# Attention in three parts: two units alone, four between the expert products, two beside the final gathers

## The chip, the cores and the metric

The kernel runs on the 8 cores of one Trainium2 chip. Each core computes one sequence of 2048 tokens by itself; nothing is exchanged between cores. The time of a run is that of the slowest core, in device microseconds, and the figure quoted is the median of three runs.

## The reference

For each of 8 sequences `x` (2048 x 1024, float32), with `xn` the layer norm of `x`, the result is `x + attention(xn) + ffn(xn)`. The second branch has its own residual, so `xn` itself is added too.

```
attention: c_q, c_kv, k_r = three small projections of xn (32 wide each)
           8 heads of 128+32: softmax(q k^T * scale) v, then W_O and b_O
ffn:       scores = xn @ router_w.T / temp; gates = 3 Sinkhorn rounds over (tokens, 8 experts)
           each token takes its 2 best experts e:
           expert e: (relu(xn @ wg[e]) * (xn @ wp[e])) @ wo[e]      (1024 -> 2048 -> 1024)
           ffn = xn + weighted sum of the two
```

## The kernel before, in words

The engines' instruction streams are written out by hand, one function per engine (`block.sync`, `gpsimd`, `tensor`, `vector`, `scalar`), and are ordered by semaphores. Each stream runs strictly in the order in which it is written.

**Stages.** First, x is loaded, normalised, transposed and projected. Then come attention units 0 to 3 (`UA`), then the 8 experts, and then attention units 4 to 7 (`UB`) together with the final sum.

**An attention unit** is 512 queries by four heads: `u // 2` chooses the queries and `u % 2` the heads. Queries are projected by `q_proj` (L575), which VectorE copies out (L1040). Then there are 16 key tiles `kt`, numbered `n = 16*u + kt` over all units. For each one TensorE does two score pairs (`scores`, L585 and L587: 64 rows of the array each, side by side), ScalarE does one exponential per pair over 128x1024 (L1282), and TensorE sums values and denominators (`values`, L600: 8 matmuls, each on 32 columns of the array, four side by side). At the end of a unit `finish_unit` on VectorE copies both sums, takes the reciprocal (L1050), and writes the normalised result `un` (L1054). `gate_steps` puts the router's Sinkhorn rounds and the token lists into units 0 and 1. `out_weights` (three steps, `WPOS`) multiplies W_O with the value weights, in units 2 and 3.

**An expert** takes at most 544 tokens, gathered by the lists. In its up products each of 16 tiles `ft` has 16 matmuls for G and 16 for P (L727, 272 columns each). ScalarE does relu of G (L1312), and VectorE multiplies by P (L1145). The down product has 5 row tiles of 32 matmuls (L740). ScalarE copies each out (L1322), and SP stores it to `out_rows`. Beside the down tiles, TensorE transposes the next expert's rows (`x_tile`, L709), and VectorE copies them (L1361). GpSimd (POOL) issues the weight loads (12 buffers `ring`, refilled as they fall free) and the gathers.

**The final sum** of row tile i (16 of them) is `combine(i)` on VectorE: two multiply-adds of gathered expert rows (L1061, L1064) and one addition of the attention output (L1068), which `out_proj` (L611, L613) makes in PSUM. POOL gathers the rows (L425, two gathers of 512 KB) into one of 2 buffers and scales x (L431). SP loads x into one of 4 buffers and stores y from it, so a buffer is refilled only after its y has landed (L301 to L310). `OPOS` places tiles 0 to 11 in units 4 to 7, three key tiles apart and then six; tiles 12 to 15 need unit 7 and stand at the end.

PSUM is four slots of two banks. Attention uses slots 0 to 2 in turn and slot 3 for the sums of `values`; the experts use all four in turn (`take`, `mtake`).

Of the kernel before, what the change touches and what calls it, by code (L numbers as in the profile page):

```python
# [8 lines left out]
F32 = mybir.dt.float32  # L9
# [3 lines left out]
AF = mybir.ActivationFunctionType  # L13
# [3 lines left out]
D = 1024  # L17
# [22 lines left out]
              "xr0", "xr1", "xr2", "xr3", "g0", "g1", "y0", "y1", "y2", "y3"]  # L40
# [4 lines left out]
                "v_h", "v_x", "v_cb", "v_y", "v_zf", "v_wc", "v_rt", "v_ob", "v_ls", "p_mv", "p_wm", "v_tk", "v_rs", "s_tr", "v_fl", "v_fl2", "t_zf",  # L45
# [30 lines left out]
WPOS = {36: 0, 44: 1, 52: 2}  # L76
# [3 lines left out]
OPOS = {}  # L80
for _i in range(8):
    OPOS[64 + 6 + 3 * _i] = _i
for _i in range(8, 12):
    OPOS[96 + 4 + 6 * (_i - 8)] = _i


def att_uses(units):

    uses = [("Q", units[0])]
    for u in units:  # L90
        for kt in range(16):
            n = 16 * u + kt
            for n2 in (2 * n, 2 * n + 1):
                uses.append(("S", n2))
                for nm, it in gate_steps(n2):
                    if nm[0] == "P":
                        uses.append((nm, it))
                    if nm in ("RK", "LS"):
                        uses.append((nm, 0))
            if n in WPOS:  # L100
                uses.append(("W", WPOS[n]))
            if kt == 8 and u + 1 in units:
                uses.append(("Q", u + 1))
            if n in OPOS:
                uses.append(("O", OPOS[n]))
    if units[-1] == 7:
        uses += [("O", i) for i in range(12, 16)]
    return uses


def att_freed(use):

    k, i = use
    if k == "Q":
        return "v_q", i + 1
    if k == "S":
        return "s_ex", i + 1
    if k == "P1":
# [11 lines left out]
    return "v_y", i + 1  # L130


def moe_uses():

    uses = [("X", 0, j) for j in range(5)]
    for e in range(E):
        for ft in range(16):
            uses += [("G", e, ft), ("P", e, ft)]
        for j in range(5):
            uses.append(("O", e, j))  # L140
            if e + 1 < E:
                uses.append(("X", e + 1, j))
    return uses


def moe_freed(use):
    k, e, i = use
    if k == "X":
        return "v_x", 5 * e + i + 1
    if k == "G":  # L150
        return "s_relu", 16 * e + i + 1
    if k == "P":
        return "v_h", 16 * e + i + 1
    return "s_ov", 5 * e + i + 1


def build_nc(T):
    NT = T // 128
    NB = T // 512
    UA, UB = [0, 1, 2, 3], [4, 5, 6, 7]  # L160
    USES_A, USES_B, USES_M = att_uses(UA), att_uses(UB), moe_uses()
    POS_A = {u: i for i, u in enumerate(USES_A)}
    POS_B = {u: i for i, u in enumerate(USES_B)}
    POS_M = {u: i for i, u in enumerate(USES_M)}
# [15 lines left out]
    with contextlib.ExitStack() as stack:  # L180
# [47 lines left out]
        xb = ring[:, 0:2, :].rearrange("p a b -> p (a b)").bitcast(F32).rearrange("p (s d) -> p s d", s=4)  # L228
        gb = ring[:, 2:4, :].rearrange("p a b -> p (a b)").bitcast(F32).rearrange("p (s k d) -> p s k d", s=2, k=2)
# [41 lines left out]
        def _(q):  # L271
# [16 lines left out]
            for e in range(E):  # L288
                for j in range(5):
# [7 lines left out]
            for i in range(NT):  # L297
                if i == 0:
                    q.wait_ge(m["t_o"], 5 * E)
                if i >= 4:  # L300
                    q.wait_ge(m["v_y"], i - 3)  # L301
                    q.dma_start(out=dy[(i - 4) * 128:(i - 3) * 128, :], in_=xb[:, i % 4, :]).then_inc(
                        m["y%d" % (i % 4)], 16)
                    q.wait_ge(m["y%d" % (i % 4)], 16 * (i // 4))
                q.dma_start(out=xb[:, i % 4, :], in_=dx[i * 128:(i + 1) * 128, :]).then_inc(m["xr%d" % (i % 4)], 16)
            for i in range(NT - 4, NT):
                q.wait_ge(m["v_y"], i + 1)
                q.dma_start(out=dy[i * 128:(i + 1) * 128, :], in_=xb[:, i % 4, :]).then_inc(m["y%d" % (i % 4)], 16)
            for s in range(4):
                q.wait_ge(m["y%d" % s], 16 * (NT // 4))  # L310
# [31 lines left out]
        def _(g):  # L342
# [45 lines left out]
            load_w(0, 6)  # L388

# [16 lines left out]
            load_w(0, 7)  # L406
# [10 lines left out]

            g.wait_ge(m["v_t"], 29)
            for s in range(3):
                g.wait_ge(m["o%d" % s], 16 * len(range(s, 5 * E, 3)))  # L420
            for i in range(NT):
                if i >= 2:
                    g.wait_ge(m["v_cb"], 2 * (i - 1))
                for k in range(2):
                    g.indirect_dma_start(out=gb[:, i % 2, k, :], out_offset=None, in_=dor,  # L425
                                         in_offset=bass.IndirectOffsetOnAxis(ap=S["sl"][:, k, i:i + 1], axis=0)
                                         ).then_inc(m["g%d" % (i % 2)], 16)
                g.wait_ge(m["xr%d" % (i % 4)], 16 * (i // 4 + 1))
                if i == 0:
                    g.wait_ge(m["v_rs"], 1)  # L430
# [979 lines left out]
```

## Time and profile before

| | us |
|---|---|
| median of three runs | 1207.96 (1206.09 to 1208.86) |
| the profiled execution's own time | 1212.09 |
| its span, on core 7, the slowest | 1210.5 |
| spans of the other seven cores | 1195.1 to 1200.4 |
| TensorE matmul busy | 1052.2 (87%) |
| ScalarE busy | 401.4 (33%) |
| VectorE busy | 308.8 (26%) |
| POOL busy | 171.8 (14%) |

The shares are means over stages that differ much, so the table says only which engine works most. PE is TensorE, PEld its weight loads, ACT ScalarE, DVE VectorE, SP the engine that issues plain transfers. PEclk is TensorE's granted clock as a share of 2.4 GHz. Times in the trace count from the span's start. All rows below are of core 7.

### The profile page before, as it was taken

Reading aid. Unit: us, or ns where it says so; the run is one execution under the profiler, and the core shown is the slowest. Engines: PE = TensorE matmul, PEld = TensorE weight load, DVE = VectorE, ACT = ScalarE, POOL = GpSimd, SP = SyncE. Lnnn points to the kernel's source line nnn. Section 1 sums busy time; section 2 is a strip of 40 time slices with the busy share of each in tenths; the row PEclk is TensorE's granted clock in tenths of the full one; section 3 lists DMA queues with packets and bytes.
Section 4 is the critical chain, followed back from the end, with each engine's and each line's share of the span. In section 5 each row is a group of like instructions: output and inputs, shape, how many; then the busy total and the mean of one; then the engine's idle time right before and its main releaser. Section 6 shows DMA issues by size and latency. Waiting matters only on the chain.

```text
span 1210.5 us, 19451 instructions; the slowest of 8 cores (1195.1 to 1210.5 us)
## 1 busy us (share of the span) xinstructions
PE 1052.2 (87%) x7758; PEld 631.2 (52%) x7758; DVE 308.8 (26%) x506; ACT 401.4 (33%) x487; POOL 171.8 (14%) x195
## 2 busy tenths in 40 slices
PE   5866677699999999999999999999999998777554
PEld 2421122487488478568658747847856863211110
DVE  5635422311011011111102101201111200664425
ACT  3757698311111111111111111111111113869660
POOL 0011200110111021021021011102100002441202
PEclk8867799899999999999999999999999998989885
DMA  9997433229989998998997998899789104775324
GB/s 271 229 152 111 81 61 53 55 34 144 196 158 143 200 179 134 150 182 147 153 190 139 142 201 160 140 190 188 136 156 177 36 24 157 233 254 173 123 86 143
DMA packets 74386, 177.98 MB, mean 147 GB/s; under 512 B 4879, under 2 KB 5135, under 8 KB 74255
## 3 DMA queue, kind: packets, MB, share of 16 engines
q0 software_dynamic: 59648, 128.75, 61.7%
q1 hardware_dynamic: 14640, 47.87, 11.2%
q8 instruction: 67, 1.10, 0.3%
q14 instruction: 31, 0.25, 0.1%
HBM read 249.25 MB, written 30.41 MB: 231 GB/s over the span
## 4 chain that ended last, share of the span: by engine, by line
PE 75%; ACT 8%; DVE 8%; issue 5%; DMA 2%; POOL 0%; DVEq 0%; SPq 0%; ACTq 0%; POOLq 0%
PE psum L727 40%; PE psum L740 23%; ACT s_Eb L1282 7%; PE psum L600 4%; PE psum L585 4%; DVE s_rz L1050 1%; DMA s_ring<-out_rows,s_sl 1%; PE psum L709 1%; DVE s_bst L873 1%; DMA s_ring<-x 1%; DVE s_ring L1064 1%; DVE s_ring L1061 1%; PE psum L611 1%; PE psum L511 1%; DVE s_ost L1018 1%
## 5 line engine op out<-in xcount | busy, mean ns | idle before, releaser
L727 PE MATMUL psum<-s_xT,s_ring 128*128 128x272 bf16 x4096 | 480.5, 280 | 12.1 <-issue 5.1
L727 PEld LDWEIGHTS psum<-s_xT,s_ring 128*128 128x128 bf16 x4096 | 400.8, 98 | 90.2 <-issue 15.5
L740 PE MATMUL psum<-s_ring,s_moe 128*128 128x512 bf16 (+1 forms) x1280 | 282.3, 379 | 0.0
L1282 ACT ACTIVATE s_Eb<-psum 128x1024 bf16<-128x1024 f32 x256 | 240.5, 1069 | 63.9 <-PE psum L587 62.5
L1312 ACT ACTIVATE s_rl<-psum 128x544 bf16<-128x544 f32 x128 | 79.9, 624 | 408.8 <-PE psum L727 356.9
L740 PEld LDWEIGHTS psum<-s_ring,s_moe 128*128 128x128 bf16 (+1 forms) x1280 | 123.5, 98 | 143.7 <-issue 0.4
L1145 DVE TENSOR_TENSOR s_moe<-s_rl,psum 128x544 bf16<-128x544 bf16 x128 | 92.4, 722 | 402.9 <-PE psum L727 351.7
L1322 ACT ACTIVATE s_ost<-psum 128x1024 f32<-128x1024 f32 (+1 forms) x40 | 40.9, 1022 | 268.1 <-PE psum L740 268.1
L585 PE MATMUL psum<-s_qt,s_P 64*128 64x512 bf16 x256 | 98.1, 422 | 27.0 <-DVE s_ring L1068 15.8
L587 PE MATMUL psum<-s_qt,s_kk 64*128 64x512 bf16 x256 | 99.5, 427 | 0.0
L600 PE MATMUL psum<-s_Eb,s_ckt 128*32 128x512 bf16 x512 | 56.6, 427 | 45.0 <-ACT s_Eb L1282 30.1
L1361 DVE COPY s_xT<-psum 128x1024 bf16<-128x1024 bf16 (+1 forms) x40 | 24.1, 611 | 235.9 <-PE psum L709 235.9
L357 POOL DMA_DIRECT2D s_ring<-wg x32 | 24.6, 773 | 401.6 <-PE psum L727 351.1
L585 PEld LDWEIGHTS psum<-s_qt,s_P 64*128 64x128 bf16 x256 | 21.3, 95 | 110.2 <-issue 110.0
L367 POOL DMA_DIRECT2D s_ring<-wexp x32 | 23.8, 747 | 288.2 <-PE psum L740 226.3
L425 POOL DMA_INDIRECT s_ring<-out_rows,s_sl x32 | 33.2, 1038 | 215.3 <-DVE s_ring L1064 111.8
L600 PEld LDWEIGHTS psum<-s_Eb,s_ckt 128*32 128x32 bf16 x512 | 15.5, 94 | 91.0 <-issue 90.4
L600 PE MATMUL psum<-s_Eb,s_cb 128*32 128x512 bf16 x512 | 56.7, 423 | 0.0
L375 POOL DMA_INDIRECT s_moe<-xn_rows,s_lst x40 | 38.5, 963 | 51.4 <-PE psum L709 28.9
L611 PE MATMUL psum<-s_wpr,s_un 128*128 128x512 bf16 x64 | 23.5, 455 | 12.9 <-DVE s_un L1054 7.8
L709 PEld LDWEIGHTS psum<-s_cb,s_moe 128*128 128x128 bf16 (+1 forms) x320 | 25.0, 148 | 14.3 <-issue 8.8
L709 PE MATMUL psum<-s_cb,s_moe 128*128 128x128 bf16 (+1 forms) x320 | 25.9, 222 | 5.3 <-DVE s_xT L1361 5.3
(167 smaller groups left out, 458.1 us busy)
## 6 DMA issues: line engine op xcount, KB each, us to landing
s_ring<-wg POOLq DMA_DIRECT2D x32, 1024.0 KB, 14.3
s_ring<-wp POOLq DMA_DIRECT2D x32, 1024.0 KB, 26.1
s_ring<-wexp POOLq DMA_DIRECT2D x32, 1024.0 KB, 20.8
s_ring<-x SPq DMA_DIRECT2D x32, 512.0 KB, 7.7
out_rows<-s_ost SPq DMA_DIRECT2D x32, 512.0 KB
y<-s_ring SPq DMA_DIRECT2D x16, 512.0 KB, 5.3
xn_rows<-s_moe SPq DMA_DIRECT2D x16, 256.0 KB, 7.5
s_ring<-wo_attn POOLq DMA_DIRECT2D x1, 2048.0 KB, 17.8
```

The source lines that it names most:

```text
L375: g.indirect_dma_start(out=xsb[0:r, j, :], out_offset=None, in_=dxn, in_offset=bass.IndirectOffsetOnAxis(ap=S["lst"][0:r, 5 * e + j:5 * e ...
L585: t.matmul(bank(2 * k), S["P96"][0:64, kt * 128:(kt + 1) * 128], S["qt"][0:64, u % 2, p, :], start=True, stop=True)
L587: t.matmul(bank(2 * k + 1), S["kk2"][64:128, kt * 128:(kt + 1) * 128], S["qt"][64:128, u % 2, p, :], start=True, stop=True).then_inc(m["t_ ...
L600: mm = t.matmul(pb[32 * j:32 * j + 32, b * 512:(b + 1) * 512], w, S["Eb"][:, (2 * n + j // 2) % 6, (j % 2) * 512:(j % 2 + 1) * 512], start ...
L611: t.matmul(o, S["un"][:, gg, i * 128:(i + 1) * 128], S["wpr"][:, gg, dh * 512:(dh + 1) * 512], start=(gg == 0), stop=False)
L709: mm = t.transpose(bankb(2 * k)[:, c * 128:c * 128 + r], xsb[0:r, j, c:D:8], S["eyeb"][0:r, 0:r])
L727: mm = t.matmul(bank(2 * k + th, HC), wt[:, c % 4, (ft % 8) * 128:(ft % 8 + 1) * 128], S["xT"][:, c, th * HC:(th + 1) * HC], start=(c == 0 ...
L740: mm = t.matmul(pb[0:r, (2 * k + dh) * 512:(2 * k + dh + 1) * 512], hT[:, f, j * 128:j * 128 + r], wt[:, f % 4, dh * 512:(dh + 1) * 512], ...
L1145: v.tensor_tensor(hT[:, ft, :].rearrange("p (a b) -> p a b", a=2), S["rl"][:, n % 2, :].rearrange("p (a b) -> p a b", a=2), slot(k).rearra ...
L1282: s.activation(out=S["Eb"][:, n2 % 6, :], in_=slot(k), func=AF.Exp, scale=SC).then_inc(m["s_ex"], 1)
L1312: s.activation(out=S["rl"][:, n % 2, :].rearrange("p (a b) -> p a b", a=2), in_=slot(k).rearrange("p (a b) -> p a b", a=2)[:, :, 0:HC], fu ...
L1322: s.activation(out=S["ost"][0:r, n % 3, :], in_=slot(k)[0:r, :], func=AF.Copy).then_inc(m["s_ov"], 1)
```

## The change

Units 0 and 1 stay alone at the start (`UA`). Units 2, 3, 4 and 5 go into the up products of experts 0, 2, 4 and 6 (`UNIT_OF`): in each `ft` a score pair follows G and another follows P, then `values` of the key tile before. There, G and P share PSUM slots 0 and 1, scores have slot 2, and the sums slot 3. Units 6 and 7 stay after the experts (`UB`). `plan()` works out the slot of every use and which use it waits for.

`out_weights` moves into unit 1. The projection of a unit's queries moves into the down product before it. Buffer 7 of expert 0's weights is loaded earlier. All 16 tiles of x are loaded during expert 7 into buffers 0 to 7 of `ring`, and POOL scales them before it waits for the expert rows. Gathers have 4 buffers. `combine` is split: `add_projection(i)` and, two key tiles later, `add_rows(i)`; for tiles 12 to 15 the rows come first. Tiles 0 to 11 stand two key tiles apart. SP only stores y.

```diff
-WPOS = {36: 0, 44: 1, 52: 2}
+WPOS = {21: 0, 26: 1, 29: 2}
...
+UA = [0, 1]
+UNIT_OF = {0: 2, 2: 3, 4: 4, 6: 5}
+UB = [6, 7]
+OPOS = {97 + 2 * _i: _i for _i in range(12)}
+def next_unit(e):
+    if e + 1 == E:
+        return UB[0]
+    return UNIT_OF.get(e + 1)
+def plan():
+    where, before, last, order = {}, {}, {}, [0, 1, 2, 3]
+    def use(u, allowed):
+        k = [x for x in order if x in allowed][0]
+        order.remove(k)
+        order.append(k)
+        where[u], before[u], last[k] = k, last.get(k), u
...
+    for e in range(E):
+        u = UNIT_OF.get(e)
+        if u is not None:
+            use(("U", u), (3,))
+        for ft in range(16):
+            use(("G", e, ft), (0, 1) if u is not None else (0, 1, 2, 3))
+            if u is not None:
+                use(("S", 32 * u + 2 * ft), (2,))
...
+        for j in range(5):
+            use(("O", e, j), (0, 1, 2))
...
@@ SP
+                if e == E - 1:
+                    for i in range(NT):
+                        if i % 8 == 0:
+                            q.wait_ge(m["t_p"], 16 * e + i + 8)
+                        q.dma_start(out=xb[:, i, :], in_=dx[i * 128:(i + 1) * 128, :]).then_inc(m["xr%d" % i], 16)
...
@@ POOL
+            for i in range(NT):
+                g.wait_ge(m["xr%d" % i], 16)
+                g.tensor_scalar(xb[:, i, :], xb[:, i, :], S["rsd"][:, i, 1:2], S["nmr"][:, i:i + 1],
+                                ALU.mult, ALU.add).then_inc(m["p_r"], 1)
             g.wait_ge(m["v_t"], 29)
...
-                if i >= 2:
-                    g.wait_ge(m["v_cb"], 2 * (i - 1))
+                if i >= 4:
+                    g.wait_ge(m["v_cb"], 2 * (i - 3))
...
@@ TensorE
+            for e in range(E):
+                u = UNIT_OF.get(e)
+                t.wait_ge(m["v_x"], 5 * (e + 1))
                 for ft in range(16):
+                    up(e, ft, 0, "G", "t_g")
+                    if u is not None:
+                        scores(u, ft, 0)
+                    up(e, ft, 1, "P", "t_p")
+                    if u is not None:
+                        scores(u, ft, 1)
+                        if ft > 0:
+                            values(u, ft - 1)
                 for j in range(5):
+                    down(e, j)
+                    if j == 0 and u is not None:
+                        values(u, 15)
+                    if j == 1 and next_unit(e) is not None:
+                        q_proj(next_unit(e))
                     if e + 1 < E:
                         x_tile(e + 1, j)
...
@@ VectorE, finish_unit: un is written before the two reductions of zst
+            def add_rows(i):
+                v.wait_ge(m["g%d" % (i % 4)], 32 * (i // 4 + 1))
...
+            def add_projection(i):
...
+                            add_projection(OPOS[n])
+                            if OPOS[n] >= 1:
+                                add_rows(OPOS[n] - 1)
+                        if n >= 121 and n <= 125:
+                            add_rows(n - 110)
...
@@ ScalarE
                     s.activation(out=S["rl"][:, n % 2, :] ... func=AF.Relu
+                    if u is not None:
+                        exp(32 * u + 2 * ft)
+                        exp(32 * u + 2 * ft + 1)
```

## Rows read from the trace of the kernel before

**Rows 1.** Stretches: length; busy PE, PEld, DVE, ACT, POOL; clock, DMA share, GB/s.
```profile
0.00:68.00 68.00, 47.39 (x318) 26.08 (x318) 41.63 (x118) 37.89 (x49) 5.81 (x12) 0.87 0.96 242
68.00:126.00 58.00, 34.27 (x234) 9.78 (x234) 26.10 (x101) 37.70 (x50) 6.13 (x6) 0.66 0.76 115
126.00:222.00 96.00, 70.34 (x648) 20.03 (x649) 27.53 (x32) 85.17 (x92) 8.71 (x10) 0.94 0.40 67
231.00:1017.00 786.00, 775.31 (x5656) 544.92 (x5656) 113.77 (x163) 119.76 (x167) 96.11 (x119) 1.00 0.81 146
1017.00:1211.00 194.00, 122.64 (x875) 28.49 (x874) 91.18 (x84) 120.86 (x129) 54.42 (x48) 0.83 0.52 175
```
**Rows 2.** The page's chain that ended last, shares by engine.
```profile
PE 75%; ACT 8%; DVE 8%; issue 5%; DMA 2%; POOL 0%; DVEq 0%; SPq 0%; ACTq 0%; POOLq 0%
```
**Rows 3.** The page's costliest groups: count, busy us, mean ns, idle before.
```profile
L1282 ACT ACTIVATE s_Eb<-psum 128x1024 bf16<-128x1024 f32 x256 | 240.5, 1069 | 63.9 <-PE psum L587 62.5
L1312 ACT ACTIVATE s_rl<-psum 128x544 bf16<-128x544 f32 x128 | 79.9, 624 | 408.8 <-PE psum L727 356.9
L1145 DVE TENSOR_TENSOR s_moe<-s_rl,psum 128x544 bf16<-128x544 bf16 x128 | 92.4, 722 | 402.9 <-PE psum L727 351.7
```
**Rows 4.** VectorE in time: ends of units 1 and 3 (start us, us).
```profile
159.59 0.69 DVE L1047 COPY s_ucp<-psum 128x512 f32<-128x512 f32 x1 [14.29 <-PE psum L600]
...
221.51 0.69 DVE L1047 COPY s_ucp<-psum 128x512 f32<-128x512 f32 x1 [20.62 <-PE psum L600]
```
**Rows 5.** ScalarE in time, in unit 3.
```profile
200.30 20.27 ACT L1282 ACTIVATE s_Eb<-psum 128x1024 bf16<-128x1024 f32 x22 [2.89 <-PE psum L587]
```
**Rows 6.** The chain in time, up product of expert 1.
```profile
339.56 51.83 PE psum L727 x446
```
**Rows 7.** TensorE in time, one output projection and one key tile after it.
```profile
1032.62 0.59 PE L611 MATMUL psum<-s_wpr,s_un 128*128 128x512 bf16 x2 [0.63 <-ACT s_Eb L1282]
1033.14 0.39 PE L613 MATMUL psum<-s_c,s_cb 1*128 1x512 bf16 x1
...
1034.31 0.40 PE L600 MATMUL psum<-s_Eb,s_ckt 128*32 128x512 bf16 x4
1034.54 0.39 PE L600 MATMUL psum<-s_Eb,s_cb 128*32 128x512 bf16 x4
1034.86 0.39 PE L585 MATMUL psum<-s_qt,s_P 64*128 64x512 bf16 x1
...
1035.09 0.38 PE L585 MATMUL psum<-s_qt,s_P 64*128 64x512 bf16 x1
...
1035.40 0.40 PE L600 MATMUL psum<-s_Eb,s_ckt 128*32 128x512 bf16 x4
```
**Rows 8.** ScalarE in time, the first exponentials after the experts.
```profile
1020.94 13.26 ACT L1282 ACTIVATE s_Eb<-psum 128x1024 bf16<-128x1024 f32 x14 [2.70 <-PE psum L587]
1035.35 5.61 ACT L1282 ACTIVATE s_Eb<-psum 128x1024 bf16<-128x1024 f32 x6 [1.15 <-PE psum L587]
1042.34 5.61 ACT L1282 ACTIVATE s_Eb<-psum 128x1024 bf16<-128x1024 f32 x6 [1.38 <-PE psum L587]
```
**Rows 9.** POOL and VectorE in time, the first gathers and their first use.
```profile
1021.15 1.02 POOL L425 DMA_INDIRECT s_ring<-out_rows,s_sl  x1 [98.25 <-DMA out_rows<-s_ost]
...
1029.95 1.28 DVE L1061 SCALAR_TENSOR_TENSOR s_ring<-s_ring,s_w 128x1024 f32<-128x1024 f32 x1 [9.64 <-DMA s_ring<-out_rows,s_sl]
```
**Rows 10.** A stretch with full transfers; columns as in rows 1.
```profile
1048.00:1054.00 6.00, 4.66 (x41) 1.21 (x41) 2.36 (x2) 4.90 (x6) 2.27 (x3) 1.00 0.96 312
```
**Rows 11.** The end, all engines in time.
```profile
1174.49 0.69 DVE L1047 COPY s_ucp<-psum 128x512 f32<-128x512 f32 x1 [17.83 <-PE psum L600]
...
1181.31 1.01 PE L611 MATMUL psum<-s_wpr,s_un 128*128 128x512 bf16 x2 [7.01 <-DVE s_un L1054]
...
1192.76 0.60 PE L613 MATMUL psum<-s_c,s_cb 1*128 1x512 bf16 x1
...
1200.95 1.22 DVE L1068 TENSOR_TENSOR s_ring<-s_ring,psum 128x1024 f32<-128x1024 f32 x1 [0.17 <-DVE s_ring L1064]
```

More of the change, by code:

```diff
@@ L297, in _ @@
             for i in range(NT):
[L298 to L310, printed above, removed]
+                if i < 12:
+                    q.wait_ge(m["v_cb"], 2 * i + 2)
+                else:
+                    q.wait_ge(m["v_y"], i + 1)
+                q.dma_start(out=dy[i * 128:(i + 1) * 128, :], in_=xb[:, i, :]).then_inc(m["ys"], 16)
+            q.wait_ge(m["ys"], 16 * NT)
             q.wait_ge(m["v_fl"], 1)
@@ new lines, in q_proj @@
+            def q_proj(u):
+                k = take(("Q", u))
+                qb, gg = u // 2, u % 2
+                if u == 0:
+                    t.wait_ge(m["s_pj"], 2 * NB)
+                for p in range(2):
+                    h = 4 * gg + 2 * p
+                    mm = t.matmul(pb[:, k * 1024 + p * 512:k * 1024 + (p + 1) * 512],
+                                  S["Gt"][64:97, h:h + 2, :].rearrange("p h c -> p (h c)"),
+                                  S["P96"][64:97, qb * 512:(qb + 1) * 512], start=True, stop=True)
+                mm.then_inc(m["t_q"], 1)
@@ new lines, in scores @@
+            def scores(u, kt, p):
+                n2 = 2 * (16 * u + kt) + p
+                k = take(("S", n2))
+                if kt == 0 and p == 0:
+                    t.wait_ge(m["v_q"], u + 1)
+                t.matmul(bank(2 * k), S["P96"][0:64, kt * 128:(kt + 1) * 128], S["qt"][0:64, u % 2, p, :],
+                         start=True, stop=True)
+                t.matmul(bank(2 * k + 1), S["kk2"][64:128, kt * 128:(kt + 1) * 128], S["qt"][64:128, u % 2, p, :],
+                         start=True, stop=True).then_inc(m["t_s"], 1)
@@ new lines, in values @@
+            def values(u, kt):
+                n = 16 * u + kt
+                t.wait_ge(m["s_ex"], 2 * n + 2)
+                if kt == 0:
+                    take(("U", u))
+                    if u == 0:
+                        t.wait_ge(m["v_tm"], 2 * NB)
+                for b, w in ((6, S["ckt"][:, kt, :]), (7, S["onesb"][:, 0:32])):
+                    for j in range(4):
+                        mm = t.matmul(pb[32 * j:32 * j + 32, b * 512:(b + 1) * 512], w,
+                                      S["Eb"][:, (2 * n + j // 2) % 6, (j % 2) * 512:(j % 2 + 1) * 512],
+                                      start=(kt == 0), stop=(kt == 15))
+                mm.then_inc(m["t_pv"], 1)
@@ L632, in attention @@
+            def attention(units, first):
+                if first:
+                    q_proj(units[0])
                 for u in units:
@@ new lines, in weights @@
+            def weights(i):
+                k = WHERE[("W", i)]
+                v.wait_ge(m["t_wp"], i + 1)
+                if i < 2:
+                    v.tensor_copy(S["wpr"][:, i, :], slot(k)).then_inc(m["v_pre"], 1)
+                else:
+                    v.wait_ge(m["qk"], 3 * 16)
+                    for dh in range(2):
+                        v.tensor_tensor(S["c0"][:, dh * 512:(dh + 1) * 512], bank(2 * k + dh)[0:1, :],
+                                        S["c0"][:, dh * 512:(dh + 1) * 512], ALU.add).then_inc(m["v_pre"], 1)
@@ L1073, in attention @@
+            def attention(units, first):
+                if first:
+                    evac_q(units[0], WHERE[("Q", units[0])])
                     v.wait_ge(m["v_tm"], 2 * NB)
@@ L1322, in _ @@
                     s.activation(out=S["ost"][0:r, n % 3, :], in_=slot(k)[0:r, :], func=AF.Copy).then_inc(m["s_ov"], 1)
-            attention(UB, POS_B)
+            for n2 in range(32 * UB[0], 32 * UB[0] + 32 * len(UB)):
+                exp(n2)
             s.wait_ge(m["v_fl"], 1)
```

606 lines of the change are left out of this document (273 added, 333 removed).

## The prediction

> **What bounds the kernel now.** I read the spans of the cores first: core 7 took 1210.5 us, the other seven 1195.1 to 1200.4, so the slowest core sets the time and all rows are its own. Then the stretches: the attention before the experts, the experts, and the rest are limited by different things [rows 1]. Before the experts, in 126 to 222 us, ScalarE is busy 85.2 of 96 us: exponentials set the pace. From 231 to 1017 us TensorE is busy 775 of 786 us at a granted clock of 1.00 (2.4 GHz), with ScalarE at 120 us: the experts are TensorE's alone. From 1017 to the end neither is full (TensorE 123, ScalarE 121 of 194 us): the stage waits in turns, for gathers, for buffers and for PSUM. The chain of waits says the same from the other end: TensorE holds 75% of it, ScalarE and VectorE 8% each [rows 2]. The reader is to see that ScalarE lies idle through the experts, 356.9 us before the relus alone [rows 3], while outside them TensorE waits for exponentials. The change puts one into the other.
>
> **Part 1: units 2 and 3 leave the first stage.** Unit 1's sums are copied at 159.59 us, unit 3's at 221.51 us: 61.9 us for two units [rows 4]. Undisturbed, exponentials follow each other at 20.27 / 22 = 0.921 us [rows 5], so 32 of them are 29.5 us and two units 59.0. The remaining 2.9 us I put down to the three output-weight steps, which move into unit 1 and are paid as before. Gain: **-59.0**. Could the experts then wait for something else? Their rows are gathered after the lists, inside unit 1 as before. Weight buffer 7 is now issued as soon as W_O has landed, earlier than before. Buffers 8 and 9 follow the last output-weight step, and are needed only by the down product, an up product later. I take nothing for these; transfers were busy for a share of 0.40 in 126 to 222 us, so there is room [rows 1]. The moved order on POOL (a wait for W_O ahead of the list arithmetic) I also take at nothing, since W_O was asked for in the second stretch and that arithmetic waits for the router anyway; at worst it delays the lists by a few us, under unit 1.
>
> **Part 2: four units inside up products.** An up tile (`ft`) is 32 matmuls at 51.83 / 446 = 0.116 us, 3.72 us [rows 6]. Added to it are two score pairs and eight `values` matmuls. One row group gives all prices at full clock [rows 7]: two `values` groups start 1034.54 - 1034.31 = 0.23 us apart, two score pairs 1035.09 - 1034.86 = 0.23, so a pass of 512 columns is about 0.22. Where the shape of the array's tiles changes, the next start is later: `values` to scores 0.32, scores to `values` 0.31, 128 rows to one row 1033.14 - 1032.62 = 0.52 for a pass and a change, so 0.30. A change of shape costs 0.09 to 0.10, say 0.095. In the new tile there are five changes (G, scores, P, scores, values, G) and four passes: 5 x 0.095 + 4 x 0.22 = 1.355 us. Over 16 tiles that is 21.7 us; the first tile has no `values`, but the last one's stand in the down product, so it cancels. Four units: 86.7. A query projection is two passes and two changes, 0.63 us, now in four down products: 2.5. Sum: **+89.2**. The bounds: with every change hidden it is 4 x 16 x 0.88 + 4 x 0.44 = 58, with a full drain at each (below) 115.
>
> A rule speaks against this part. The Trainium skill, TensorEngine Tiling (Array Packing), section Key Properties, says that changing the tiling mode drains TensorE. In rows 7 a lone pass of 512 columns is busy for 0.38 to 0.40 us where a stream takes 0.22, so a full drain would be 0.17 per change, and 64 tiles x 5 x (0.17 - 0.095) = +24 us on the sum. The measured 0.30 to 0.32 at a change contradicts a full drain for neighbours of just these shapes; scores next to a 272-column expert product stand in no row.
>
> What hides the rest: per tile of 5.07 us ScalarE has a relu of 0.62 and two exponentials of 1.07, 2.8 us, and VectorE 0.72 [rows 3]. The tight place is the second score pair: there is one slot for scores, so it waits for the first pair's exponential, and behind it on TensorE stand `values` and the next G. From the end of G to its turn there are a pass, two changes and P's 16 matmuls: 0.22 + 0.19 + 1.86 = 2.27 us; ScalarE needs 0.62 + 1.07 = 1.69 and two hand-overs. It should arrive in time, with some 0.3 us to spare; each 0.1 us too late would be 6.4 us over 64 tiles. Weight transfers are unchanged in number and have longer tiles to hide behind; their share was 0.81 in the experts [rows 1].
>
> **Part 3: the stage after the experts.** It lasted 194 us [rows 1]. New, from the last down matmul:
> - 1.5 us to the first exponential (estimate: the last output copy of about 1.0 us and a hand-over; queries are already projected, where before it took 3.9 us from 1017 to 1020.94 [rows 8]).
> - 64 exponentials at 13.26 / 14 = 0.947: 60.6 us [rows 8].
> - 12 output projections two key tiles apart, each leaving ScalarE idle for 1.15 to 1.38 us, because it takes a slot and TensorE's turn [rows 8]: 12 x 1.27 = 15.2.
> - One query projection 0.6. `finish_unit(6)` holds VectorE for some 6.8 us [rows 11] while the next projection's slot waits behind it; about 3 us of exponentials are in hand: 3.5.
> - The last `values`, 0.9. Sum so far 82.3.
> - VectorE per row tile has 1.28 + 1.28 + 1.22 [rows 9, 11] and gaps, about 4.0 us, against 5.1 us per two key tiles: it keeps up. Its row additions for tiles 11 to 15 must precede `finish_unit(7)`; I let them end 1 us late.
> - Then as before: copies to the first projection 1181.31 - 1174.49 = 6.8 us, less 1.3 for two reductions now placed behind `un` (estimate from the 0.69 of a copy of the same size); four projections to 1192.76 + 0.60 = 12.0; the last addition 1.4; from its end, 1202.17, to the span's end 8.3 [rows 11]. Sum 27.4, with 0.2 for hand-overs.
>
> Together 82.3 + 1 + 27.4 = 110.7 against 194: **-83.3**. What covers the transfers: 32 gathers and 12 stores of 0.524 MB precede the end of unit 7, 23.1 MB. At 312 GB/s, reached at a share of 0.96 [rows 10], that is 74 us from the first gather, which came 4 us after the experts [rows 9]; it ends at 78, just under 83. x costs nothing there any more: its loads and POOL's 16 scalings lie in expert 7, where no next weights are loaded, and must be done within its down product. In the old stage the first rows were usable 8.8 us after the first gather was issued [rows 9]; now their first use comes after the second projection, at about 12 us, so the start nearly fits.
>
> **Sum.** -59.0 + 89.2 - 83.3 = -53.1 us. Against the profiled execution's own 1212.1 us: 1159.0. The median of the runs is 4.1 us lower, and I keep that distance: **1155 us**.
>
> **Rivals.**
> - *Full drain, or a late second score pair*: +24 us, **1179**. For it: no row shows these neighbours. Against: 0.30 to 0.32 at every change in rows 7.
> - *Shape changes hidden* behind the long expert products: 89.2 falls to 58, **1124**. Against: the same rows.
> - *Transfers bound the last stage*: at three quarters of the full share, 244 GB/s, 23.1 MB take 95 us after the first 4 instead of ending under 83: +16, **1171**. For it: the old stage moved 175 GB/s at a share of 0.52. Against: rows 10.
> - *The early x doesn't free the stage*, because a gather still waits for VectorE four tiles before: if half of the 83 us comes back, **1197**.
> - *Slower*: the clock falls in the four mixed up products. In 68 to 126 us the same score and `values` matmuls ran at a granted clock of 0.66 with TensorE busy 34 of 58 us [rows 1]. A mixed up product is 16 x 5.07 = 81 us; at 0.66 it is 123, and four add 167: **1322**. It decides from a clock of 0.86 on, where 4 x 81 x (1 / 0.86 - 1) = 53 eats the gain. Against: the clock was 0.94 in 126 to 222 us although TensorE waited there for every key tile, and 1.00 in the experts, and in a mixed tile a matmul is always queued.
>
> **Chances.** Forecast 0.62 (its own range 1140 to 1167), drain or late pair 0.13, hidden changes 0.09, transfers 0.09, early x useless 0.04, clock 0.03. 1126 to 1182 leaves out under 2 in 10. About 0.2% is what a measurement of this kernel can tell from no change. All cases but the last are faster: 0.95; 0.02 for no change, by several mishaps at once; 0.03 slower.
>
> **What would show it.** Right: mixed up products of 80 to 82 us beside plain ones of 60, at a clock of 1.00; the first expert about 59 us earlier; about 111 us from the last down matmul to the end; idle of 1.2 us per projection on ScalarE; all scalings on POOL done before the last store of expert rows. Wrong: scores starting over 0.4 us after the last expert matmul, TensorE waiting for an exponential in the mixed tiles, VectorE waiting for gathers through the last stage, or a clock below 0.9 in experts 0, 2, 4, 6.

## The result, and the profile after

The changed kernel takes **1176.84 us** (median; 1208.41 before on the same chip, four runs each), a ratio of 0.9746 with a 95% interval of 0.9701 to 0.9791: 31.6 us less. The forecast was 53.1 us less. The direction held, and so did the wide range (1126 to 1182); the forecast's own range (1140 to 1167) did not, and the point was 21.8 us too low. In some executions of either kernel one die runs slower; the profile of the changed kernel is such a one (cores 6 and 7 took 1184.2 and 1195.9 us), so its rows below are of core 0 (1157.6 us) where no other core is named, and the figures of experiments leave such executions, or that die in them, out.

Windows by stage, core 0, columns as in [rows 1]:
```profile
66.00:123.00 57.00, 35.02 (x230) 9.64 (x228) 24.87 (x96) 37.50 (x50) 7.62 (x8) 0.63 0.93 139
123.00:167.00 44.00, 30.41 (x292) 11.84 (x293) 22.70 (x32) 26.09 (x28) 8.17 (x10) 0.85 0.76 121
167.00:1038.00 871.00, 863.11 (x6401) 554.10 (x6430) 144.07 (x191) 243.66 (x295) 115.82 (x135) 1.00 0.81 141
1038.00:1158.00 120.00, 76.04 (x479) 17.05 (x484) 74.25 (x69) 61.22 (x65) 32.74 (x32) 0.81 0.67 213
```
TensorE is busy 863 of 871 us in the experts at a granted clock of 1.00, as it was at 775 of 786 before, and ScalarE now works there (244 us beside 120). The page's chain of the slowest core:
```profile
PE 80%; issue 6%; ACT 5%; DVE 5%; another core or an unknown queue 2%; DMA 1%; DVEq 0%; SPq 0%; ACTq 0%
```
Against [rows 2], TensorE's share is up and the others' down; new is a share released by nothing that the profile knows. It comes back below.

| stage, core 0 | before | after | difference | forecast |
|---|---|---|---|---|
| to the first up matmul | 227.0 | 166.8 | -60.2 | -59.0 |
| experts, to the last down matmul | 778.5 | 871.1 | +92.6 | +89.2 |
| from there to the span's end | 194.8 | 119.6 | -75.2 | -83.3 |
| sum | 1200.3 | 1157.5 | -42.8 | -53.1 |

So core 0 misses the forecast by 10.3 us, 8.1 of them in the last stage. The rest of the miss is between cores. In the kernel before, the means of the eight cores lay within some 7 us of each other (1197 to 1204 in the eleven runs beside experiments 8 to 10). Now one die is later: in three runs the means of cores 0 to 3 are 1160 to 1163 us and of cores 4 to 7 1166 to 1175. I call them the earlier and the later die. Experiments 1 to 7 ran on one chip, 8 to 10 on a second, 11 on a third; in 1 to 7 and 11 the later die is cores 0 to 3, in 8 to 10 it is cores 4 to 7.

The end of unit 1, which was at 155.45 on this core before (159.59 on core 7 [rows 4]):
```profile
156.90 0.69 DVE L1077 COPY s_ucp<-psum 128x512 f32<-128x512 f32 x1 [4.28 <-PE psum L626]
```
One mixed tile (an `ft` with attention inside), TensorE and one exponential in time (start, us), to set beside [rows 6, 7]:
```profile
411.71 2.03 PE L733 MATMUL psum<-s_xT,s_ring 128*128 128x272 bf16 x16
413.67 0.39 PE L612 MATMUL psum<-s_qt,s_P 64*128 64x512 bf16 x1
...
413.99 2.03 PE L733 MATMUL psum<-s_xT,s_ring 128*128 128x272 bf16 x16
...
415.95 0.39 PE L612 MATMUL psum<-s_qt,s_P 64*128 64x512 bf16 x1
...
416.27 0.40 PE L626 MATMUL psum<-s_Eb,s_ckt 128*32 128x512 bf16 x4
416.45 1.02 ACT L1333 ACTIVATE s_Eb<-psum 128x1024 bf16<-128x1024 f32 x1 [1.02 <-PE psum L614]
416.50 0.39 PE L626 MATMUL psum<-s_Eb,s_cb 128*32 128x512 bf16 x4
416.82 1.45 PE L733 MATMUL psum<-s_xT,s_ring 128*128 128x272 bf16 x11
```
The tile is 416.82 - 411.71 = 5.11 us (forecast 5.07). Starts lie apart: scores to P 413.99 - 413.67 = 0.32, scores to `values` 416.27 - 415.95 = 0.32, `values` to G 416.82 - 416.50 = 0.32, and `values` to `values`, one shape, 416.50 - 416.27 = 0.23. On this core no TensorE row of the experts waits for an exponential. Mixed up products last 80.1 us, plain ones 59.2.

The last stage on ScalarE (in brackets: idle before, and what ended it), to set beside [rows 8]:
```profile
1039.38 3.72 ACT L1333 ACTIVATE s_Eb<-psum 128x1024 bf16<-128x1024 f32 x4
1044.27 3.77 ACT L1333 ACTIVATE s_Eb<-psum 128x1024 bf16<-128x1024 f32 x4 [1.17 <-PE psum L614]
1049.19 3.77 ACT L1333 ACTIVATE s_Eb<-psum 128x1024 bf16<-128x1024 f32 x4 [1.15 <-PE psum L614]
...
1067.37 3.77 ACT L1333 ACTIVATE s_Eb<-psum 128x1024 bf16<-128x1024 f32 x4 [4.34 <-PE psum L614]
...
1087.55 1.94 ACT L1333 ACTIVATE s_Eb<-psum 128x1024 bf16<-128x1024 f32 x2 [1.56 <-PE psum L614]
1093.79 1.94 ACT L1333 ACTIVATE s_Eb<-psum 128x1024 bf16<-128x1024 f32 x2 [4.30 <-PE psum L614]
1098.74 1.94 ACT L1333 ACTIVATE s_Eb<-psum 128x1024 bf16<-128x1024 f32 x2 [3.00 <-PE psum L614]
```
1.15 us per projection is a little under the forecast's 1.27. 4.34, 4.30 and 3.00 are not. What VectorE and TensorE did there:
```profile
1059.31 2.67 DVE L1097 SCALAR_TENSOR_TENSOR s_ring<-s_ring,s_w 128x1024 f32<-128x1024 f32 x2
...
1061.90 1.22 DVE L1069 CAST s_qt<-psum 128x1024 bf16<-128x1024 f32 x1
...
1063.58 0.38 PE L637 MATMUL psum<-s_wpr,s_un 128*128 128x512 bf16 x1 [2.07 <-DVE s_qt L1069]
...
1086.47 3.35 DVE L1080 RECIPROCAL s_rz<-s_zcp 128x512 f32<-128x512 f32 x1
...
1091.72 1.22 DVE L1106 TENSOR_TENSOR s_ring<-s_ring,psum 128x1024 f32<-128x1024 f32 x1
...
1093.09 0.58 PE L612 MATMUL psum<-s_qt,s_P 64*128 64x512 bf16 x1 [4.87 <-DVE s_ring L1106]
```
The copy of unit 7's queries stands on VectorE behind two row additions; until it is done, its PSUM slot is taken and TensorE stands before the next projection. At 1086 the finish of unit 6 holds VectorE, and scores wait for the slot of a projection that VectorE could not yet add. After each of these pauses matmuls of 512 columns take 0.6 us for a while, the lower level of the clock.

The end, to set beside [rows 11]:
```profile
1123.15 2.67 DVE L1097 SCALAR_TENSOR_TENSOR s_ring<-s_ring,s_w 128x1024 f32<-128x1024 f32 x2 [3.42 <-DMA s_ring<-out_rows,s_sl]
...
1126.24 2.67 DVE L1097 SCALAR_TENSOR_TENSOR s_ring<-s_ring,s_w 128x1024 f32<-128x1024 f32 x2 [0.42 <-DMA s_ring<-out_rows,s_sl]
...
1128.83 0.68 DVE L1077 COPY s_ucp<-psum 128x512 f32<-128x512 f32 x1
...
1134.89 0.63 PE L637 MATMUL psum<-s_wpr,s_un 128*128 128x512 bf16 x1 [10.33 <-DVE s_un L1082]
...
1146.66 1.22 DVE L1106 TENSOR_TENSOR s_ring<-s_ring,psum 128x1024 f32<-128x1024 f32 x1 [1.78 <-PE psum L639]
```
The last group of `values` matmuls starts at 1124.16; their sums are copied at 1128.83, because VectorE waits for the gathers of row tiles 14 and 15. And on core 5, of the later die, ScalarE in the same stage:
```profile
1055.19 1.05 ACT L1333 ACTIVATE s_Eb<-psum 128x1024 bf16<-128x1024 f32 x1
1062.43 1.94 ACT L1333 ACTIVATE s_Eb<-psum 128x1024 bf16<-128x1024 f32 x2 [6.19 <-remote]
```
The scores for it were there at about 1057.5, and nothing in the trace released it at 1062.43. This wait ends 12 us behind the first of eight gathers that POOL issues back to back from 1050.58 to 1059.21. Core 0 has the same eight from 1042.35 to 1051.22, and no such wait. I call these late starts; `remote` is the view's word where nothing on the core's own trace ended the wait. In none of the 14 profiles does a core of the earlier die show a `remote` wait on TensorE, ScalarE or VectorE.

### The profile page after: what moved, and what is told of

Its sections match the earlier page's. It is cut to its first block, busy times and chain, and to the rows that moved or that the text cites. A ratio compares the mean times of both kernels' runs of the same rounds, so it can differ in the third digit from the quotient of the medians.

```text
span 1195.9 us, 19441 instructions; the slowest of 8 cores (1157.6 to 1195.9 us)
## 1 busy us (share of the span) xinstructions
PE 1069.2 (89%) x7758; PEld 619.9 (52%) x7758; DVE 308.1 (26%) x506; ACT 408.2 (34%) x487; POOL 167.6 (14%) x195
## 4 chain that ended last, share of the span: by engine, by line
PE 80%; issue 6%; ACT 5%; DVE 5%; another core or an unknown queue 2%; DMA 1%; DVEq 0%; SPq 0%; ACTq 0%
PE psum L733 40%; PE psum L747 23%; PE psum L612 5%; PE psum L626 5%; ACT s_Eb L1333 4%; PE psum L637 1%; PE psum L722 1%; DVE s_bst L902 1%; DMA s_ring<-x 1%; PE psum L639 1%; PE psum L533 1%; DVE s_ost L1047 1%; DVE s_rz L1080 1%; PE psum L653 0%
## 5 line engine op out<-in xcount | busy, mean ns | idle before, releaser
L733 PE MATMUL psum<-s_xT,s_ring 128*128 128x272 bf16 x4096 | 504.1, 281 | 8.6 <-DVE s_xT L1188 6.1
L733 PEld LDWEIGHTS psum<-s_xT,s_ring 128*128 128x128 bf16 x4096 | 392.1, 98 | 122.2 <-issue 50.6
L1333 ACT ACTIVATE s_Eb<-psum 128x1024 bf16<-128x1024 f32 x256 | 253.9, 1026 | 153.7 <-PE psum L614 110.2
L612 PE MATMUL psum<-s_qt,s_P 64*128 64x512 bf16 x256 | 103.2, 432 | 38.1 <-ACT s_Eb L1333 27.4
L614 PE MATMUL psum<-s_qt,s_kk 64*128 64x512 bf16 x256 | 103.7, 434 | 0.0
L1097 DVE SCALAR_TENSOR_TENSOR s_ring<-s_ring,s_w 128x1024 f32<-128x1024 f32 x32 | 40.7, 1283 | 4.7 <-DMA s_ring<-out_rows,s_sl 2.7
L1106 DVE TENSOR_TENSOR s_ring<-s_ring,psum 128x1024 f32<-128x1024 f32 x16 | 19.5, 1220 | 59.1 <-PE psum L639 47.1
```

Of the source, the lines that this page charges most:

```text
L612: t.matmul(bank(2 * k), S["P96"][0:64, kt * 128:(kt + 1) * 128], S["qt"][0:64, u % 2, p, :], start=True, stop=True)
L614: t.matmul(bank(2 * k + 1), S["kk2"][64:128, kt * 128:(kt + 1) * 128], S["qt"][64:128, u % 2, p, :], start=True, stop=True).then_inc(m["t_ ...
L733: mm = t.matmul(bank(2 * k + th, HC), wt[:, c % 4, (ft % 8) * 128:(ft % 8 + 1) * 128], S["xT"][:, c, th * HC:(th + 1) * HC], start=(c == 0 ...
L1097: v.scalar_tensor_tensor(xt, gb[:, i % 4, k, :], S["w12"][:, k, i:i + 1], xt, ALU.mult, ALU.add).then_inc(m["v_cb"], 1)
L1333: s.activation(out=S["Eb"][:, n2 % 6, :], in_=slot(WHERE[("S", n2)]), func=AF.Exp, scale=SC).then_inc(m["s_ex"], 1)
```

## The experiments

The edits are shown shortened, some of them in words. **Theory A**: the prices of parts 1 and 2 are right; the last stage is longer by three stalls behind VectorE, and the later die loses more through late starts while gathers are outstanding. **Theory B**: transfers bound the last stage, and mending VectorE's order only moves the wait. A further rival puts the loss into the mixed up products. "Earlier die" figures are means over its four cores and over 5 to 10 executions, with a standard error of 0.2 to 0.7 us. The changed kernel, run again beside experiments 1 to 3 and on the chip of 1 to 7 (the control):

> The changed kernel once more, unedited, as the measure for the three beside it. Both theories: 0.973 to 0.977 of the kernel before, 1174 to 1180 us.

Measured: earlier die **1160.7 us**, the whole 1178.2 at best, with the later die's mean at 1173.4; the last stage takes 119.8 to 121.5 us on the earlier die and 127.2 to 128.3 on the later one. The ratio came out at 0.983 (0.975 to 0.990), above the 0.973 to 0.977 expected; its interval overlaps the first. The wholes of experiments 1 to 3 are 1173.2, 1170.8 and 1170.7 at best.

**1. Unit 7's query projection in the last down product.**
```diff
+                    if j == 3 and e + 1 == E:
+                        q_proj(UB[1])            # and evac_q on VectorE
-   if kt == 8 and (u + 1 in units or ...): q_proj(u + 1)      # in unit 6
```


> Unit 7's query projection and its copy move from the middle of unit 6 into the last down product. Theory A (three stalls behind VectorE make the last stage longer than forecast): ScalarE's wait of 4.34 us in the middle of unit 6 falls to the 1.15 of an ordinary projection, and the last stage is 3.2 us shorter, 1174 us where the changed kernel has 1177. Theory B (the gathers bound the last stage, VectorE only hides it): that wait goes too, but the additions then wait for gathers longer, and the time stays within 1 us.

Measured: earlier die 1156.8, -3.9 us. ScalarE on core 6, at the place of the 4.34:
```profile
1060.05 3.77 ACT L1339 ACTIVATE s_Eb<-psum 128x1024 bf16<-128x1024 f32 x4 [1.15 <-PE psum L616]
1064.97 3.77 ACT L1339 ACTIVATE s_Eb<-psum 128x1024 bf16<-128x1024 f32 x4 [1.15 <-PE psum L616]
```
The stall is gone and the end comes as much earlier, as theory A has it.

**2. The finish of unit 6 spread over six key tiles.**
```diff
-   if kt == 0: finish_unit(6)
+   if kt == 0: the two copies
+   if kt == 2: the reciprocal;  kt == 4: the product;  kt == 6: the two reductions
```


> Of unit 6's finish only the two PSUM copies stay at the head of unit 7; the reciprocal, the product and the two reductions go, one by one, two, four and six key tiles later, between the projections. Theory A: the ScalarE waits of 4.30 and 3.00 us behind it fall to about 1.2 each, 5 us in all, 1172 us. Theory B: VectorE has the same work and the gathers 12 to 15 come when they come, so the last values of unit 7 are earlier but the end is not: within 1 us of 1177.

Measured: earlier die 1156.4, -4.3 us. On core 4 the waits of 4.30 and 3.00 have become:
```profile
1098.42 1.94 ACT L1353 ACTIVATE s_Eb<-psum 128x1024 bf16<-128x1024 f32 x2 [1.15 <-PE psum L614]
1101.02 1.94 ACT L1353 ACTIVATE s_Eb<-psum 128x1024 bf16<-128x1024 f32 x2 [0.66 <-PE psum L614]
1103.82 3.77 ACT L1353 ACTIVATE s_Eb<-psum 128x1024 bf16<-128x1024 f32 x4 [0.86 <-PE psum L614]
```
Theory A again.

**3. Values of two key tiles together.**
```diff
-                        if ft > 0:
-                            values(u, ft - 1)
+                        if ft % 2 == 1:
+                            if ft >= 3:
+                                values(u, ft - 2)
+                            values(u, ft - 1)
```


> In the mixed up products the values of two key tiles stand together in every second tile, so that two tiles hold nine changes of array shape in place of ten; the work is the same. If a change costs 0.095 us (the forecast's price): 64 x 0.5 x 0.095 = 3.0 us less, 1174 us, and a mixed up product 0.8 us shorter (80.1 to 79.3). If a change is a full drain of 0.17: 5.4 us less, 1.4 per up product. If changes are hidden behind the expert products: no difference.

Measured: earlier die 1156.9, -3.9 us; the experts there take 867.7 to 868.4 us where the control has 871.2 to 872.1, so 2.8 to 4.4 of it is theirs. A mixed up product falls by 1.2 us to 78.9, of which some 0.4 is one key tile's `values` that now stand behind its last matmul. That is the forecast's price of a change, between "hidden" (0) and a full drain (5.4).

**4. One unit back in the first stage.**
```diff
-UA = [0, 1]
-UNIT_OF = {0: 2, 2: 3, 4: 4, 6: 5}
+UA = [0, 1, 2]
+UNIT_OF = {2: 3, 4: 4, 6: 5}
```


> One of the four units inside up products goes back to the first stage (three units alone, three inside, two at the end). By the forecast's prices: 29.5 us more before the experts, 16 x 1.355 = 21.7 us less in them, +7.8 us: 1184 to 1186 us where the changed kernel has 1177 to 1178. Rival: a mixed up product costs more than its TensorE time on the die whose cores are slower in the changed kernel (80.6 to 82.3 us there beside 80.1), and that die sets the end: then the slowest core loses only 4 to 6 us and the other die 7.8.

Measured: earlier die 1167.4, +6.6 us; the whole is 1189.4, 11 above the control's best. The first up matmul is 29.3 us later, the experts 22 to 23 us shorter. On the earlier die the exchange is what the prices say (+7.8). The rival isn't decided: the 1189.4 is one execution, in which core 3 alone took 1187.8, and the later die's mean rose by 5.8 (1173.4 to 1179.2). Its mixed up products do last longer, 80.4 to 81.3 us on cores 0 to 2 beside 80.1, in this run too.

**5. x loaded behind the last store of expert rows.**
```diff
             for e in range(E):
-                if e == E - 1:  (the 16 loads of x)
                 for j in range(5):  (stores of expert rows)
+            (the 16 loads of x)
```


> The loads of x are issued behind the last stores of expert rows, as in the kernel before, and POOL scales them there; all else is as changed. Forecast: they add 8.4 MB, 27 us of full transfers, to a stage whose own 74 us of transfers end just before its 83 us of attention, so 15 to 25 us more, 1192 to 1202. Rival (the early x does not matter, VectorE's order sets the gathers): within 3 us of 1177.

Measured: earlier die 1188.0, **+27.3 us**, above the 15 to 25 expected; the whole is 1195.8 at best, inside the 1192 to 1202. VectorE on core 4:
```profile
1076.23 2.68 DVE L1093 SCALAR_TENSOR_TENSOR s_ring<-s_ring,s_w 128x1024 f32<-128x1024 f32 x2 [24.72 <-DMA s_ring<-out_rows,s_sl]
```
The first gathered rows are used at 1076 where the control's core 4 has 1050: POOL's 16 scalings wait for x, and they stand ahead of the gathers, so the first gather is issued at 1069.6 in place of 1041.9. Of the 25 us from the first scaling to the first gather about 20 are the scalings themselves. So the cause is less the 27 us of transfers that were expected than POOL's order, which the changed kernel has and the kernel before did not (there each pair of gathers stood ahead of its scaling). What late x costs with the gathers first was not run. On the later die the last stage is no longer than on the earlier one here (144.7 to 147.1 us beside 144.8 to 148.1): on core 3 ScalarE has no scores to work on for 22 us of it anyway.

**6. Eight pairs of buffers for gathered rows.**
```diff
-                if i >= 4:
-                    g.wait_ge(m["v_cb"], 2 * (i - 3))
+                if i >= 8:
+                    g.wait_ge(m["v_cb"], 2 * (i - 7))
```


> Gathered rows get eight pairs of buffers in place of four (four more in the storage of the experts' products, free by then). Theory A (the last gathers come late because they wait for VectorE to free a pair): VectorE's 3.8 us of waiting for pairs 14 and 15 goes and the last finish starts with the last values, 3 to 4 us less. Theory B (transfers bound the stage): the gathers are only asked for earlier and land at the same time, no difference.

Measured: earlier die 1156.0, -4.8 us, as theory A has it. The later die is *later*: its last stage takes 129.0 to 136.6 us, where it took 127 to 128. Neither theory said so, and the whole is no better for it (1185.6 where the control has 1178.2 at best). On core 1 of it, ScalarE and VectorE behind a burst of 18 gathers (the last row is the burst's end; it began at 1049.50):
```profile
1059.10 1.22 DVE L1111 TENSOR_TENSOR s_ring<-s_ring,psum 128x1024 f32<-128x1024 f32 x1 [7.13 <-remote]
...
1071.49 1.02 ACT L1338 ACTIVATE s_Eb<-psum 128x1024 bf16<-128x1024 f32 x1 [15.47 <-remote]
```
```profile
1071.28 0.95 POOL L457 DMA_INDIRECT s_ring<-out_rows,s_sl  x1 [0.27 <-issue]
```
With 8 to 10 gathers ScalarE's late starts were 4 to 9 us, where a core had one; behind this burst the longest on the later die's cores are 10.0, 15.5, 4.5 and 19.2 (on the third VectorE has one of 13.1). In the kernel before, where at most four gathers are out, ScalarE of core 5 has none in its last stage.

**7. No gathers.** The 32 gathers and the waits for them are left out, so the additions take what is in the buffers.
```diff
-            for i in range(NT):  (two gathers each)
```


> The 32 gathers at the end are left out; the additions take what is in the buffers, the rest of the work is the same. Theory A: the die whose cores need 127 us for the last stage, beside 120 on the other, loses its extra 7 us to late starts of ScalarE and VectorE while POOL's gathers run; without them both dies need the same 113 to 117. Rival: the extra has another cause, and that die stays 6 to 8 us longer in the last stage.

Measured: the last stage takes 114.0 to 115.1 us on the earlier die and 114.3 to 116.7 on the later one. The extra 7 us of the later die's last stage are gone with the gathers; the earlier die gains 5.7 us (1155.0), which is all that waiting for gathers costs it. Theory B falls. The later die still comes 8 us later as a whole (1163.2 at best), by its start of the experts (171 to 176 us beside 166 to 169) and its mixed up products (81 us and more).

**8. Gathers paced.** Same four pairs of buffers; each pair behind a score pair.
```diff
+                if i >= 1:
+                    g.wait_ge(m["t_s"], 2 * (96 + (8 * i + 4) // 5) + 1)
                 if i >= 4:
```


> POOL issues each pair of gathers behind a score pair of the attention (one pair of gathers per 1.6 key tiles), with the same four pairs of buffers; in the changed kernel the first four pairs are issued in one burst. Theory A (ScalarE and VectorE of one die start late while many gathers are outstanding: 5 to 9 us behind a burst of 8 to 10 gathers, 10 to 19 us behind the burst of 18 with eight pairs of buffers): that die's last stage falls from 121 to 127 us to the 117 to 121 of the other, and the slowest core gains 4 to 7 us; the other die gains nothing. Rival (the late starts hang on the full transfer engines, not on what is outstanding): the same late starts come a few us later, no gain.

Measured: 0.978 (0.971 to 0.984), 1170.8 to 1175.6 us. The ratio is no better than the first result's 0.975, so the 4 to 7 us expected of the whole aren't shown. Inside the run the effect does show: the later die's last stage is 121.4 to 123.2 us, a little above the expected 117 to 121, without a late start, and its mean is 7 us above the earlier die's (1160.2, unchanged), where the first result had 10.

**9 and 10. Edits 1, 2, 3 and 6 together, with the pacing and without.**

> All of it together: early query projection of unit 7, split finish of unit 6, paired values, eight pairs of buffers, and paced gathers. On the die without late starts the parts alone gave 4.0, 4.3, 3.9 and 4.8 us of 1160.7; if they add up, 1144. Theory A: the other die follows with 1150 to 1156, and the time is 1153 to 1160 where the changed kernel has 1177. Rival (pacing does not help): that die stays at 1165 to 1175.

> The same without the pacing. On the die without late starts 1144 as well, or 1 us less. Theory A: the burst of 16 or more gathers makes the other die's ScalarE and VectorE wait 10 to 19 us in the last stage, and the slowest core is at 1165 to 1172, 10 to 15 us behind the paced kernel. Rival: both kernels have the same time.

Measured: paced **1161.6 us** (1161.1 to 1161.9), ratio 0.967 (0.961 to 0.973); unpaced 1174.1 (1171.5 to 1184.6), 0.975 (0.971 to 0.980). Each is about 2 us above the range expected for its whole. On the earlier die 1150.9 and 1149.5: the four gains don't add up to 17 us, but to 10 and 11. (I think because edits 2 and 6 shorten the same lag of VectorE before the last finish; that isn't shown.) On the later die the two differ by 9 us, 1157.8 and 1166.8. ScalarE of core 5, paced and unpaced, the longest wait of the stage's first half:
```profile
1049.28 3.88 ACT L1368 ACTIVATE s_Eb<-psum 128x1024 bf16<-128x1024 f32 x4 [2.90 <-PE psum L623]
```
```profile
1072.94 3.77 ACT L1366 ACTIVATE s_Eb<-psum 128x1024 bf16<-128x1024 f32 x4 [17.98 <-remote]
```
The two kernels differ in the pacing alone: the same gathers, spread, leave nothing of the 18 us. Whether the number of gathers out at once counts, or their rate, these runs don't separate.

**11. The gathers of the experts' rows paced as well.** They come in bursts of five. In unit 1 of the control ScalarE of core 1 has this behind them:
```profile
139.18 5.71 ACT L1333 ACTIVATE s_Eb<-psum 128x1024 bf16<-128x1024 f32 x6 [3.15 <-remote]
```
And of the waits of experiment 9 (us in total, times, longest) this is left on core 5, all in the experts:
```profile
ACT s_rl L1403 <- remote: 16.6, 4, 4.9
```
```diff
+                    if j >= 1:
+                        if e == 0:
+                            g.wait_ge(m["t_s"], 41 + 4 * j)
+                        else:
+                            g.wait_ge(m["t_g"], 16 * (e - 1) + 1 + j)
```


> The all-together kernel with paced gathers (e9), and POOL's five gathers of an expert's rows are paced as well: one per two key tiles in unit 1, one per tile of the up product later. Theory A (bursts of gathers make the later die's ScalarE start late): its wait of 3.15 us in unit 1, and the scattered ones that lengthen its mixed up products by 0.4 to 1.2 us, go; its slowest core gains 3 to 6 us, 1156 to 1159 where e9 has 1162, and the earlier die stays within 1 us of its 1151. Rival (five small gathers are too few to matter; those waits come with the weight transfers): no change on either die.

Measured: **1157.0 us** (two runs, 1156.9 and 1157.1), ratio **0.9595** (0.9564 to 0.9626). The later die's mean is 1152.5, the earlier die's 1151.4: they are one again. This ran on the third chip, and neither the control nor experiment 9 ran there. So the 4.6 us below experiment 9 are a comparison across chips, and the two ratios' intervals touch; that this chip has a later die at all is seen from the late starts that its cores 2 and 3 still have in the last stage. Core 2 of the later die, ScalarE and POOL in unit 1:
```profile
129.94 12.94 ACT L1373 ACTIVATE s_Eb<-psum 128x1024 bf16<-128x1024 f32 x14 [0.41 <-PE psum L628]
143.04 5.61 ACT L1373 ACTIVATE s_Eb<-psum 128x1024 bf16<-128x1024 f32 x6 [0.17 <-PE psum L628]
```
```profile
134.26 1.00 POOL L408 DMA_INDIRECT s_moe<-xn_rows,s_lst  x1 [2.98 <-PE psum L628]
137.38 0.96 POOL L408 DMA_INDIRECT s_moe<-xn_rows,s_lst  x1 [2.13 <-PE psum L628]
```
The mixed up products on cores 2 and 3 are 78.9 us, the earlier die's figure; in experiment 9 the later die had 79.2 to 80.2. No late start of a relu is left there. Of exponentials core 2 has one (3.5 us), core 3 three (10.5), in the last stage: the pacing of the final gathers doesn't remove all of them.

## Why the prediction was right, and where it was not

- **Part 1, -59.0: right** (-60.2). 59 us is the exponentials of two units at the price of [rows 5]. Nothing that was moved into unit 1 came due late on core 0: its unit 1 ends 1.5 us later than before.
- **Part 2, +89.2: right within 3.4** (+92.6). The tile costs 5.11 us where 5.07 was forecast. A pair of experts, one mixed, takes 23.6 us more (20.9 in the up product, 2.7 behind it, where the last `values` and the query projection stand); the forecast has 22.3. (The upper bound of 115 comes to 114 by its own terms.) The price of a change of shape, 0.095, was taken from neighbours of other shapes [rows 7] and held for the expert products: 0.212 us from the last G matmul to the scores against 0.116 between two of them, so 0.096; 0.32 against 0.22 to 0.23 at the others. By the Trainium skill, TensorEngine Tiling (Array Packing), section Key Properties, a change of tiling mode drains TensorE; no run here shows a full drain of 0.17, and experiment 3 puts the sum of 32 changes at 3 to 4 us.
- **The second score pair, 0.3 us to spare: right on the earlier die only.** TensorE waits for no exponential in the mixed tiles of core 0. On core 5, of the later die, it waits 0.5 to 1.1 us in three of the four mixed up products, which is one of the forecast's own signs of being wrong. The longest, behind a late relu:
```profile
838.88 0.62 ACT L1368 ACTIVATE s_rl<-psum 128x544 bf16<-128x544 f32 x1 [2.54 <-remote]
840.57 0.37 PE L612 MATMUL psum<-s_qt,s_P 64*128 64x512 bf16 x1 [1.11 <-ACT s_Eb L1333]
```
- **The clock: right.** 1.00 through 871 us. The rival that ends slower (0.66) didn't occur; TensorE is busy 863 of 871 us there.
- **Part 3, -83.3: too much by 8.1.** The first exponential came 1.5 us after the last down matmul as forecast, 1.15 us went per projection, the end from the sums' copy to the span's end was 28.7 (27.4 forecast). The terms that failed are "One query projection 0.6" (4.34 - 1.15 = 3.2 by the rows, 3.9 by experiment 1), "`finish_unit(6)` ... 3.5" (1.56 + 4.30 + 3.00 less three ordinary waits of 1.15 gives 5.4; experiment 2 takes back 4.3), and "I let them end 1 us late" (VectorE waited 3.84 us for the last gathers; experiment 6 takes back 4.8). By the rows that is 2.6, 1.9 and 2.8 us over the forecast's terms. All three are one oversight: "it keeps up" was worked out from VectorE's work per row tile against the pace of two key tiles. Its *order* was not walked through: what stands behind two row additions, or behind 6.8 us of a finish, is a PSUM slot, and through it TensorE and ScalarE. With all three mended the earlier die's last stage is 110.9 to 113.2 us (experiment 10, which has eight pairs of buffers), close to the 110.7 that was forecast.
- **Early x at no cost: right.** Plain up products last 59.2 us as before. The rival that called it useless had half of the 83 us come back; 8 came back. The 27 us of experiment 5 are the price of late x with POOL's scalings ahead of the gathers, not of late x alone.
- **"Transfers bound the last stage" (1171): wrong cause, near the number.** Without gathers the earlier die gains 5.7 us only. The measured 1176.8 lies between this rival and the full drain (1179), and neither was the cause; that the wide range held, although the later die's loss stood in no term of it, is in part luck.
- **"The median of the runs is 4.1 us lower, and I keep that distance": failed.** It takes for granted that the eight cores shift together. The later die gave up about 10 us more, by late starts behind bursts of gathers: about 7 us in the last stage, the rest before the experts and in the mixed up products (that gathers cause this rest too is shown by experiment 11 alone). This isn't in the sum and no rival has it. The trace of before had the hint, in the waits of its core 7 (us in total, times, longest):
```profile
ACT s_rl L1312 <- remote: 37.5, 6, 6.8
```
Cores 5 and 6 had 29.8 and 34.5 us of it, cores 0 to 4 none. In plain up products, with four PSUM slots for G and P, most of that was hidden (60.6 us beside 59.2 on core 7, next to nothing on cores 5 and 6). In the mixed ones G and P have two slots, scores one, and ScalarE has more than four times as much to do per tile (0.62 + 2 x 1.02 us beside 0.62), so it shows. And the four pairs of gather buffers, which I counted as help for transfers, made the last stage's burst twice as long as before.

Of the missing 21.5 us, 3.4 less 1.2 are thus in the sizes of parts 1 and 2, 8 in VectorE's order in the last stage, and the remaining 11 in the later die (experiment 7 takes its part of the last stage away, experiment 11, on another chip, all of it).

## What to carry to other kernels

When work is interleaved, check for every instruction on the helping engine what resource it releases and what stands ahead of it in that engine's order; a sum of busy times against a pace says nothing of that. More buffers let a queue run further ahead, and in these runs a burst of indirect gathers made other engines of one die's cores start late: pace them by the consumer's progress instead. And forecast the slowest core, not a core.

## What the runs showed of the hardware that was not expected

- **Late starts.** Behind 8 to 10 gathers of 128 rows of 4 KB issued back to back (1.2 us apart), ScalarE or VectorE of one die's cores started 4 to 9 us after everything in the trace that it needed, behind 16 to 18 gathers up to 19 us; the other die's cores, with the same gathers, never did. Spread to one pair per 1.6 key tiles, about 4 us, the long ones are gone. What the engines wait for stays open. The trace has records of two instruction queues, and on core 1 of experiment 6 one of them lands at 1069.45, 2 us before ScalarE starts again; but on core 5 of the first profile none lands between 1053.23 and 1072.02, while the wait ends at 1062.43, and on core 2 of experiment 6 a wait ends at 1063.95, before the record there lands (1064.13). Why only one die does this, and why it is a different one on another chip, was not tried. The Trainium skill, Runtime: NRT & Kernel Launch, section Instruction fetch mechanics, says that each engine's sequencer fetches its instructions by a DMA queue of its own, and that the cost of going from one block to the next is mostly hidden; were the late starts such fetches, it would not be hidden here beside gathers, but no run shows that they are.
- **A change of array shape** costs 0.096 to 0.103 us at the full clock also beside 272-column products of the full array.
